# Row transposes of a five-layer graph network: from TensorE to short-run loads and VectorE

### Which function is being tuned?

```python
x = _layernorm(x + _L0_gnn_ref(x, adj, ...))       # attention, 12 heads, masked by adj > 0
x = _layernorm(x + _L1_gnn_ref(x, adj, ...))       # two graph convolutions in sequence
x = _layernorm(x + _L2_gnn_ref(x, adj, adj, ...))  # attention, 12 heads, adj added, output projection
x = _layernorm(x + _L3_gnn_ref(x, adj, ...))       # one graph convolution
# attention:   q, k, v = x @ Wq, x @ Wk, x @ Wv;  softmax(q k^T * scale + bias) @ v
# convolution: a = softmax(h h^T / sqrt(D)); delta = a * adj; attn = delta / (rowsum(delta) + 1e-10)
#   ctx = triu(attn, 1) @ (h Wl + bl) + diag(attn) * (h Ws + bs) + tril(attn, -1) @ (h Wr + br)
#   h = relu(norm(ctx) * g + beta)
```

### What was edited?

TensorE's row transposes are gone. A pair's rows are loaded by 12 DMAs (3 column chunks x 4 groups of 32 partitions), each of 256 runs of 128 bytes, so that 32x32 blocks already lie in transposed places, and one VectorE transpose over 128x768 turns every block in itself and writes `hT`. ScalarE rounds `hT` to `xT_hi` in one operation, and GpSimd, no longer VectorE, subtracts to get `xT_lo`. `xT_hi` and `xT_lo` have two buffers each, and rows are prepared one pair earlier: in attention step i transposes pair i+2 and loads pair i+3.

```diff
+    square_view = lambda a: a.rearrange("g q d -> (g q) d").rearrange("(j n i) (c b e) -> j c b i n e", i=SQ, n=G2 // SQ, c=C, e=SQ)
...
-        x_in = [sb(f"x_in{s}", [128, 2, D]) for s in range(2)]
+        x_in = [sb(f"x_in{s}", [128, C, G2 // SQ, SQ]) for s in range(2)]
...
-        xT_hi = sb("xT_hi", [128, C, G2], FP32R)
-        xT_lo = sb("xT_lo", [128, C, G2], FP32R)
+        xT_hi = [sb(f"xT_hi{s}", [128, C, G2], FP32R) for s in range(2)]
+        xT_lo = [sb(f"xT_lo{s}", [128, C, G2], FP32R) for s in range(2)]
...
             def load_x(ph, j, s):
...
-                hold(sp, rows_transposed, 2 * (J - 1))
+                hold(sp, rows_transposed, J - 1)
...
-                sp.dma_start(x_in[s][:, :, :], pair_view(ph["src"])[j]).then_inc(x_loaded[s], 16)
+                for c in range(C):
+                    for b in range(128 // SQ):
+                        sp.dma_start(x_in[s][b * SQ:(b + 1) * SQ, c, :, :], square_view(ph["src"])[j, c, b]).then_inc(x_loaded[s], 16)
...
-                    if nph:
+                    nph, nj = rows_of(ph, i + 2)
+                    if ph["kind"] == "attention":
+                        if not is_last(i):
+                            load_x(*rows_of(ph, i + 3), 1 - s)
+                    elif nph:
                         load_x(nph, nj, s)
...
         def _(pe):
-            def transpose_rows(ph, j, s, banks, frees, graphs=(0, 1)):
...
-                    for c in range(C):
-                        last = nc.tensor.transpose(banks[g][:, c * 128:(c + 1) * 128],
-                                                   x_in[s][:, g, c * 128:(c + 1) * 128], ident[:, :])
-                    last.then_inc(rows_transposed, 1)
...
                     if opening:
-                        opening_qk(J, 0, q_in_psum, [[(xT_lo_ready, 2 * J + 2), (xT_hi_ready, 2 * J + 2)], []], start)
+                        pe.wait_ge(xT_hi_ready, i + 2 + P0)
+                        pe.wait_ge(xT_lo_ready, i + 2 + P0)
+                        opening_qk(o, 0, q_in_psum, [[(v_ready, 2 * J - 1)], [(v_ready, 2 * J)]], start)
...
                     context(I, 0, is_first(i))
-                    if is_last(i):
-                        first_rows(ph["p"] + 1)
-                    else:
-                        transpose_rows(ph, i + 1, o, RING_BANKS[2:4],
-                                       [[(self_ready, 2 * I + 1)], [(sides_ready, 4 * I + 3)]])
                     context(I, 1, is_first(i))
...
+            def rows_high(ph, j, s):
...
+                nc.scalar.activation(xT_hi[s][:, :, :], hT[:, :, :], ACT.Copy).then_inc(xT_hi_ready, 1)
...
+            def transpose_rows(ph, j, s):
...
+                dve.wait_ge(x_loaded[s], 12 * slot_count(J, s))
+                hold(dve, xT_lo_ready, J)
+                user, at = previous_rows(ph, j, 1)
+                if user and user["kind"] == "gcn":
+                    dve.wait_ge(u_in_psum, 2 * (at + 1 + PAIRS * user["k"]))
+                nc.vector.transpose(hT[:, :, :].rearrange("p c q -> p (c q)"),
+                                    x_in[s][:, :, :, :].rearrange("p c n e -> p (c n e)")).then_inc(rows_transposed, 1)
...
+            def rows_low(ph, j, s):
...
+                pool.wait_ge(xT_hi_ready, j + 1 + PAIRS * ph["p"])
+                nc.gpsimd.tensor_tensor(xT_lo[s][:, :, :], hT[:, :, :], xT_hi[s][:, :, :].bitcast(FP32),
+                                        ALU.subtract).then_inc(xT_lo_ready, 1)
```

More of the change, by code:

```diff
@@ L44, in build @@
     G2 = 2 * N
+    SQ = 32
     MASKED = -9000000000000000.0
@@ L216, in build @@
         bo_added = sem("bo_added")
-        hT_ready, hT_hi_ready, hT_lo_ready = sem("hT_ready"), sem("hT_hi_ready"), sem("hT_lo_ready")
         u_in_psum, u_nmax_ready, u_bias_ready, u_exp_ready = sem("u_in_psum"), sem("u_nmax_ready"), sem("u_bias_ready"), sem("u_exp_ready")
@@ L245, in slot_count, with run_pairs @@
             return 8 * n + 16 - 8 * s
-        def run_pairs(eng, step, unrolled=2):
+        def run_pairs(eng, step, unrolled=2, tail=2):
             for i in range(unrolled):
                 step(i, i % 2)
-            with eng.Fori(unrolled // 2, PAIRS // 2 - 1) as half:
+            with eng.Fori(unrolled // 2, (PAIRS - tail) // 2) as half:
                 step(2 * half, 0)
                 step(2 * half + 1, 1)
-            step(PAIRS - 2, 0)
-            step(PAIRS - 1, 1)
+            for i in range(PAIRS - tail, PAIRS):
+                step(i, i % 2)
         PREPARING = 12
@@ L288, in closed_by, with rows_of, previous_rows @@
             return None, None
+        def rows_of(ph, j):
+            if isinstance(j, int) and j >= PAIRS:
+                return (PHASES[ph["p"] + 1], j - PAIRS) if ph["p"] + 1 < len(PHASES) else (None, None)
+            return ph, j
+        def previous_rows(ph, j, back):
+            if isinstance(j, int) and j < back:
+                return (PHASES[ph["p"] - 1], j - back + PAIRS) if ph["p"] else (None, None)
+            return ph, j - back
         def is_last(i):
@@ L350, in _ @@
             load_adj(PHASES[0], 1, 1)
+            load_x(PHASES[0], 2, 0)
             for ph in PHASES:
@@ L355, in step @@
                 def step(i, s):
-                    nph, nj = ph, i + 2
-                    if isinstance(i, int) and i >= PAIRS - 2:
-                        nph, nj = PHASES[ph["p"] + 1] if ph["p"] + 1 < len(PHASES) else None, i + 2 - PAIRS
-                    if nph:
+                    nph, nj = rows_of(ph, i + 2)
[3 more added lines that the diff above has]
+                    elif nph:
                         load_x(nph, nj, s)
@@ L370, in step @@
                         load_adj(nph, nj, s)
-                run_pairs(sp, step)
+                run_pairs(sp, step, tail=4)
+                if ph["p"] + 1 < len(PHASES) and PHASES[ph["p"] + 1]["kind"] == "attention":
+                    load_x(PHASES[ph["p"] + 1], 2, 0)
                 for g in range(2):
@@ L413, in attention @@
                 w = {"hi": w_hi[ws], "lo": w_lo[ws]}
-                xT = {"hi": xT_hi, "lo": xT_lo}
                 def await_weight(n, c=C - 1):
@@ L418, in await_weight, with wide @@
                     pe.wait_ge(w_lo_ready, blocks_before(ph["p"]) + C * n + c + 1)
-                def wide(dst, weight, m, first=False):
+                def wide(dst, s, weight, m, first=False):
+                    xT = {"hi": xT_hi[s], "lo": xT_lo[s]}
                     steps = [(a, b, c) for c in range(C) for a, b in (("hi", "hi"), ("hi", "lo"), ("lo", "hi"))]
@@ L428, in wide, with opening_qk @@
                     return last
-                def opening_qk(j, weight, in_psum, frees, first=False):
+                def opening_qk(s, weight, in_psum, frees, first=False):
                     for half, ms in enumerate(((0, 1), (2,))):
@@ L434, in opening_qk, with opening_v @@
                         for n, m in enumerate(ms):
-                            last = wide(PROJ_BANKS[half][:, n * G2:(n + 1) * G2], weight, m, first and m == 0)
+                            last = wide(PROJ_BANKS[half][:, n * G2:(n + 1) * G2], s, weight, m, first and m == 0)
                         last.then_inc(in_psum, 1)
-                def opening_v(J, g):
+                def opening_v(J, s, g):
+                    xT = {"hi": xT_hi[s], "lo": xT_lo[s]}
                     hold(pe, k_ready, 2 * J + 1 + g)
@@ L525, in step @@
                     start = isinstance(i, int) and i == -1
-                    rows_free = [[(v_ready, 2 * J - 1)], [(v_ready, 2 * J)]]
+                    P0 = PAIRS * ph["p"]
+                    if start and before:
+                        pe.wait_ge(dT_ready, 2 * PAIRS * (before["k"] + 1))
                     if main and ph["masked"]:
-                        if opening:
-                            transpose_rows(ph, i + 1, o, PROJ_BANKS, rows_free)
                         if not is_first(i):
@@ L537, in step @@
                             weigh_values(I - 1, R0 - 2, o, 1)
-                        if opening:
-                            transpose_rows(ph, i + 1, o, PROJ_BANKS, rows_free, (0,))
                         scores(I, s, 0, is_first(i))
-                        if opening:
-                            transpose_rows(ph, i + 1, o, PROJ_BANKS, rows_free, (1,))
                         if not is_first(i):
@@ L551, in step @@
                     if opening:
-                        opening_qk(J, 1, k_in_psum, [[(q_ready, 2 * J + 1)], [(q_ready, 2 * J + 2)]])
+                        opening_qk(o, 1, k_in_psum, [[(q_ready, 2 * J + 1)], [(q_ready, 2 * J + 2)]])
                     if start:
@@ L558, in step @@
                         if opening:
-                            opening_v(J, 0)
-                            opening_v(J, 1)
+                            opening_v(J, o, 0)
+                            opening_v(J, o, 1)
                         if main:
@@ L591, in convolution, with products_of_rows @@
                 w = {"hi": w_hi[ws], "lo": w_lo[ws]}
```

(99 more changed lines are left out.)

### What does the profiler show before the change?

How to read it: one execution, slowest core, us unless ns; L and a number is a source line. 1 busy time by engine, 2 the same in 40 slices (tenths; PEclk the granted TensorE clock), 3 DMA queues, 4 the chain that set the end, 5 groups by cost and what they waited for, 6 DMA issues and landing times.

```text
span 2608.0 us, 74640 instructions
## 1 busy us (share of the span) xinstructions
PE 2557.2 (98%) x21504; PEld 2400.3 (92%) x21504; DVE 2230.8 (86%) x8860; ACT 1734.3 (66%) x6065; POOL 694.2 (27%) x1451
## 2 busy tenths in 40 slices
PE   8999999989999999999999999999999989999998
PEld 7998998988999999999999989999999979999998
DVE  6998888887887877888888889998888888888888
ACT  6888888884554444566555577877777775655655
POOL 0000000001111111333333334443344342333333
PEclk9999999999999999999999999999999999999999
DMA  4222222223222222432332232111221122323322
GB/s 136 66 80 81 67 74 77 68 76 108 66 65 64 65 68 65 136 97 85 101 95 86 89 99 82 61 61 60 78 63 60 60 73 88 101 85 96 99 84 77
DMA packets 178023, 211.41 MB, mean 81 GB/s; under 512 B 13808, under 2 KB 177904, under 8 KB 177904
## 3 DMA queue, kind: packets, MB, share of 16 engines
q1 hardware_dynamic: 177904, 210.16, 26.3%
HBM read 147.20 MB, written 62.91 MB: 81 GB/s over the span
## 4 chain that ended last, share of the span: by engine, by line
PE 95%; DVE 3%; issue 1%; ACT 1%; POOL 0%; DMA 0%; SPq 0%; DVEq 0%; POOLq 0%; ACTq 0%
PE bank L620 34%; PE bank L426 16%; PE bank L442 8%; PE bank L483 6%; PE bank L602 5%; PE bank L389 4%; PE bank L517 4%; PE bank L457 4%; PE bank L648 4%; PE bank L501 3%; PE bank L638 2%; PE bank L639 2%; PE bank L627 1%; PE bank L511 1%; DVE xT_lo L999 1%
## 5 line engine op out<-in xcount | busy, mean ns | idle before, releaser
L767 ACT ACTIVATE prob<-score,neg_max 128x128 f32<-128x128 f32 x1536 | 596.1, 394 | 73.5 <-DVE neg_max L1043 72.9
L620 PE MATMUL bank<-w_hi,xT_hi 128*128 128x384 f32 x1728 | 599.4, 347 | 5.1 <-issue 5.1
L620 PE MATMUL bank<-w_hi,xT_lo 128*128 128x384 f32 x1728 | 583.1, 337 | 0.0
L620 PE MATMUL bank<-w_lo,xT_hi 128*128 128x384 f32 x1728 | 583.0, 337 | 0.0
L426 PE MATMUL bank<-xT_hi,w_hi 128*128 128x256 f32 x1152 | 334.8, 291 | 13.8 <-DVE w_lo L947 6.8
L620 PEld LDWEIGHTS bank<-w_hi,xT_hi 128*128 128x128 f32 x1728 | 325.3, 188 | 5.4 <-issue 5.4
L620 PEld LDWEIGHTS bank<-w_lo,xT_hi 128*128 128x128 f32 x1728 | 325.6, 188 | 0.0
L620 PEld LDWEIGHTS bank<-w_hi,xT_lo 128*128 128x128 f32 x1728 | 324.8, 188 | 0.0
L426 PE MATMUL bank<-xT_hi,w_lo 128*128 128x256 f32 x1152 | 324.6, 282 | 0.0
L426 PE MATMUL bank<-xT_lo,w_hi 128*128 128x256 f32 x1152 | 324.5, 282 | 0.0
L767 ACT ACTIVATION_READ_ACCUMULATOR prob<-score,neg_max 128x1 f32 x1536 | 295.3, 192 | 0.0
(11 more groups left out here) (128 smaller groups left out, 6591.2 us busy)
## 6 DMA issues: line engine op xcount, KB each, us to landing
between<-y_out SPq DMA_DIRECT2D x256, 192.0 KB, 1.9
x_in<-between SPq DMA_DIRECT2D x128, 384.0 KB, 3.9
x_res<-between SPq DMA_DIRECT2D x96, 384.0 KB, 3.4
adj_in<-in_adj SPq DMA_DIRECT2D x160, 128.0 KB, 3.1
x_in<-in_x SPq DMA_DIRECT2D x32, 384.0 KB, 4.1
x_res<-in_x SPq DMA_DIRECT2D x32, 384.0 KB, 3.4
out_dram<-y_out SPq DMA_DIRECT2D x64, 192.0 KB, 1.9
w_raw<-in_L_gnn_Wk SPq DMA_DIRECT2D x2, 576.0 KB, 6.2
```

The costliest lines, as they stand in the source:

```text
L620: last = nc.tensor.matmul(dst, xT[a][:, c, g * N:(g + 1) * N], w[b][:, weight, c, :], start=x == 0, stop=x == len(steps) - 1)
L767: last = nc.scalar.activation(prob[g][:, r, m, :], score[g][:, r, m, :], ACT.Exp, bias=neg_max[g][:, hd:hd + 1], scale=-1.0, accum_out=p_s ...
```

### How fast was the old version?

| | |
|---|---|
| time, median of 3 (range) | 2614.72 us (2610.34 to 2615.64) |
| profiled execution: its own time, its span | 2609.74 us, 2608.0 us |
| TensorE matmul busy | 2557.2 us, 98% of the span |
| VectorE / ScalarE / GpSimd busy | 2230.8 (86%) / 1734.3 (66%) / 694.2 us (27%) |
| chain that ended last | PE 95%, DVE 3%, issue 1%, ACT 1% |
| VectorE busy in the unmasked attention, 1480 to 2100 us | 553.74 of 620 us |
| DMA | 211.41 MB, 81 GB/s over the span |

### What was expected?

TensorE's queue, busy 2557 of 2608 us, was taken to set the end. Transposes removed (115 us) plus masked-attention waits (at most 22) gave up to 137 us; less a fifth, the forecast was 2505 us, range 2470 to 2610.

### Did it help?

The edit cost 3.4% of the run time.

The kernel became slower: 2701.8 us median (2700.94 to 2707.84) against 2614.5 us, a ratio of 1.034 (95% interval 1.033 to 1.036). The forecast was 2505 us.

What follows compares the result with a forecast made beforehand.

Steps and rivals of the forecast that it cites:

- what comes in lies beside the chain: Work added on VectorE (about 0.9 us a pass), GpSimd (27% busy) and the loads was claimed not to lengthen TensorE's queue.
- the chain: The chain of waits that sets the kernel's end, running along TensorE's queue nearly everywhere; TensorE busy 2557 of 2608 us.
- The transposes on TensorE: Six row transposes on the chain in every pair; removing them was to save 115 us, 0.66 us per convolution pair.
- the 63 of the sum: The convolutions' part of the predicted transpose saving: 96 pairs x 0.66 us.
- up to 0.7 us of waiting for the low half of the rows: Masked attention: chain leaves TensorE for 0.56 us plus some 0.1 of issue; earlier rows save at most 32 x 0.7 = 22 us.
- 0.96 us of transposes in an unmasked one: Unmasked attention pair: row transposes of 0.48 us stand twice on the chain; removal saves 32 x 0.96 us.
- the 137 that the prediction added up: Whole kernel: largest saving, 115 us of row transposes plus at most 22 us of masked-attention waits.
- VectorE's 89%: Unmasked attention: VectorE already near 89% busy, a reason to expect part of the saving to be lost.
- a fifth (27 us): Share of the up to 137 us saving expected to be lost to VectorE and a longer start.
- The doubt: The loads: 3072 runs of 128 bytes a pair, guessed at about 30 ns each, 6 us a pair, fitting the pair.
- strongest way to a slower kernel: Loads: at 70 ns per 128-byte packet VectorE waits for rows every pair, about 2680 us; slower overall had chance 0.19.
- VectorE's even balance: VectorE loses two subtractions of 0.558 us a pair and gains one 128x768 pass of about 0.9 us, staying even.

### Why was the prediction wrong?

**The main cause.** The prediction said that what comes in lies beside the chain, and booked the subtraction that makes the low half of the rows on GpSimd as free, since GpSimd was 27% busy. That step failed. The subtraction took 1.85 us, not the 1.47 us of GpSimd's multiply over the same 128x768, and, what matters more, once in nearly every convolution pair and unmasked attention pair a VectorE operation with its operands in SBUF stood until it was done: one over 128x1 took 1.83 us beside it instead of 0.15. Three groups of VectorE operations that the diff does not touch went from 143 to 345 us. With the subtraction left out and all else kept, the kernel took 2547.6 us instead of 2701.8, and those operations had their old lengths again. The converse holds: the kernel before with one such subtraction added to each convolution pair, its result unused, went from 2612.7 to 2657.4 us. Neither GpSimd's own queue nor a wait for its result explains this: GpSimd stood idle for at least 1.9 us after each subtraction, and no wait of TensorE ends with the subtraction.

The Trainium skill, page "SBUF — State Buffer", section "Who interferes with whom", describes this: GpSimd and VectorE share one pair of SBUF ports as an exclusive lock, and a VectorE instruction with two SBUF inputs "contends with a GpSimd instruction that reads SBUF, not with one that only writes it". This case agrees: with two fills of 128x768, which read nothing, in place of the subtraction, the two-input operations over 128x128 and 128x1 ran at 289 and 154 ns in the mean; beside the subtraction they took up to 1.98 us. The page also names VectorE's tensor-scalar operations, which have one tensor as input, as able to contend; with the fills the one over 128x2 took 0.75 us in the mean instead of 0.15, and that kernel took 2601.3 us.

**Why standing became time.** In a convolution pair VectorE was busy 11.6 to 12.5 us of 14.0 before (330.55, 356.31 and 348.27 us in the stretches of 400 us from 620, 1060 and 2160 us). About 1.6 us of standing a pair (157 us over 96 pairs) makes its queue, with the waits between it and TensorE, longer than TensorE's: the pairs of the three convolutions went to 14.27, 15.27 and 14.97 us, and TensorE waited for VectorE's low halves (`side_lo`) and copies (`score`) of the projections. Waits of TensorE in the kernel after, from 1080 to 1500 us (total us, times, longest):

```profile
PE bank L633 <- DVE side_lo L1315: 25.4, 27, 1.1
PE bank L623 <- DVE score L1297: 11.4, 28, 1.2
```

In the kernel before TensorE waited for none of this there (TensorE busy for 400.00 of the 400 us from 1080). In the unmasked attention the operation that normalises the rows stood about 1.45 us in nearly every pair, and the pair grew by 0.71 us over its length without the subtraction. The share of GpSimd told nothing; what counted was how much of VectorE its operation stops.

**The transposes on TensorE: right in the convolutions.** The prediction took 0.66 us of row transposes off TensorE in each convolution pair. With the subtraction left out the pairs of the three convolutions shortened by 0.69, 0.42 and 0.65 us, 56 us over 96 pairs against the 63 of the sum.

**Wrong in the attention phases.** The prediction booked 0.66 us of transposes plus up to 0.7 us of waiting for the low half of the rows in a masked attention pair, and 0.96 us of transposes in an unmasked one. Even without the subtraction the pairs changed by -0.10 and +0.05 us: about 73 us of the 137 that the prediction added up did not come (32 x (1.36 - 0.10) + 32 x (0.96 + 0.05)). The chain ran through these pieces, but another engine was right behind. In the masked attention the transposes filled a wait for ScalarE. TensorE before, then after, at the same place of a pair:

```profile
306.46 0.82 PE L389 MATMUL bank<-ident,x_in 128*128 128x128 f32 x6
307.39 0.86 PE L501 MATMUL bank<-prob,v 128*32 128x128 f32 x24
```

```profile
308.58 0.49 PE L473 MATMUL bank<-ident,prob 128*128 128x128 f32 x3
309.84 0.86 PE L491 MATMUL bank<-prob,v 128*32 128x128 f32 x24 [0.77 <-ACT prob L761]
```

Where six transposes stood, TensorE now waits 0.77 us for ScalarE's copy of the transposed probabilities. Over the 26 masked pairs from 100 to 560 us (total us, times, longest), TensorE's waits for the low half of the rows before, and for that copy after:

```profile
PE bank L426 <- DVE xT_lo L999: 3.3, 9, 1.3
```

```profile
PE bank L491 <- ACT prob L761: 18.4, 26, 0.8
```

So the wait for the low half, booked at up to 0.7 us a pair, cost TensorE's matmuls 0.13 us a pair: the chain went through VectorE while TensorE still had work. And the 0.66 us of transposes came back as 0.71 us of waiting. In the unmasked attention it is VectorE that TensorE then waits for. Its waits for VectorE's low half of the attention result, 1500 to 2100 us before, and 1500 to 2080 us with the subtraction left out:

```profile
PE bank L517 <- DVE attT_lo L1093: 1.1, 1, 1.1
```

```profile
PE bank L508 <- DVE attT_lo L1072: 19.7, 29, 2.0
```

That is 0.68 us a pair, with VectorE 90% busy (523 of 580 us). Whether VectorE's amount of work or its order sets this length was not tried. The prediction named VectorE's 89% in this phase, and took only a fifth (27 us) off the saving for it and the start. What is left of the 73 us, 46, is about what the kernel without the subtraction (2547.6 us) lies above the forecast of 2505.

**The doubt was the wrong one.** The prediction's strongest way to a slower kernel, 70 ns for each 128-byte packet, did not happen; that its 2680 us lies near the result is chance. One load in long runs in place of the twelve took 10 us off. The queue was busy 32.6% of 16 engines over 2698.8 us with short runs and 25.6% over 2689.9 us with long ones, 3059 us of engine time apart; with the 62 ns of the mean packet for each of the 40,960 long ones, the 491,520 short packets and 28,160 more packets that go with the greater number of transfers come to about 11 ns each, an estimate. The prediction had guessed 30.

**VectorE's even balance was right as work.** The prediction set one transpose on VectorE, assumed at 0.9 us, against two subtractions of 0.558 us that left. The transpose took 0.977 us, and over the kernel 156.3 us of transposes came for 174.5 us of subtractions; what VectorE gained in busy time was the standing.

### What carries over to other kernels?

Before work goes to GpSimd, count which VectorE operations will run beside it: those with their operands in SBUF can stand for its whole length, and then count as busy; the sign is an operation that grows without a change of its own, above all a tiny one, and on the timeline a GpSimd instruction that ends with it. A piece of the chain is worth its length only if what the next instruction needs from the other engines has been ready for that long: look at when it was ready before booking the saving.

### What did the hardware show that was not expected?

- Twelve transfers of 32 KB in 128-byte runs landed in 1.9 us each in the median, against 3.9 us for one of 384 KB in 1536-byte runs. Their cost was on the issuing queue: twelve issues took 5.88 us in a row (near 1005 us). At the start the first mask ran 4.5 us later than before; with one long load in place of the twelve it ran at about 15 us instead of 20.5.
- VectorE turned 24 blocks of 32x32 on all 128 partitions (128x768, FP32) in 0.977 us, hardly more than its 0.958 us for a multiply over the same shape. No transpose ran beside a long GpSimd operation here, so whether it would be held is open.
- The score operations of VectorE, with one input in PSUM and one in SBUF, were not held: 293 ns at most over all 768 of the masked attention, of which 253 ran beside GpSimd's subtraction, and 292 over the 768 of the unmasked one, where GpSimd's multiplies of 1.47 us run beside them.
- A GpSimd fill that reads nothing also holds VectorE's tensor-scalar operations: with fills in place of the subtraction the one that normalises the attention rows (128x384) took 721 ns in the mean instead of 467.
